# Blending scores as rows of 512 columns, and the slot block's scaling moved

## The diff under test

The scores are multiplied the other way round: `av`, repeated in 32 columns, is the stationary operand, and 512 columns of `apart` move, so that a score comes out as a row, the same in 32 partitions; the two batches of a pair times two halves of the nodes fill four groups of 32 partitions. ScalarE takes the exponential of all 128x512, four transposes bring the values back to nodes on partitions, and VectorE reads every 32nd column. The transposes stand behind the next pair's "h" transposes. For the first pairs, the hidden matmuls and the tanh of pair 1 are put ahead of the transposes and the copy of neighbour pair 2. The slot block scales no tile; `blend_pairs` scales all eight tiles of each pair.

```diff
@@ -2023,9 +2023,6 @@
                     dve.wait_ge(rounded, 2)
                     dve.tensor_tensor(hyp.picks[F:P, :], pick_all[F:P, :], pick_hi[F:P, :], ALU.subtract)
 
-SCALED = 5
-
-
 def hypergraph_layer(nc, m, g, d):
 
     name = "hyp"
@@ -2289,11 +2286,6 @@
                     dve.wait_ge(picked, k + 2)
 
                 dve.reciprocal(coef_sum[:], coef_sum[:]).then_inc(inverted, 1)
-                dve.wait_ge(inverted, 1)
-                dve.wait_ge(share_added, count * NT + 1)
-                for t in range(SCALED):
-                    row = m.h[:, t, :, :]
-                    dve.tensor_tensor(row, row, along(coef_sum, t), ALU.mult)
                 dve.wait_ge(folded, 1)
                 folds = m.ps_misc[:, 1, :]
                 for r in range(2):
@@ -2329,6 +2321,7 @@
         apart = sb("apart", [P, 2, N])
         norm_t = sb("norm_t", [P, N])
         first = sb("first", [P, QB, NT, 2])
+        score_exp = sb("score_exp", [P, HALF])
         mean, var = sb("mean", [P, QB, NT, 2]), sb("var", [P, QB, NT, 2])
         sq = m.marks[:].rearrange("p (t b f) -> p t b f", b=2, f=F)
 
@@ -2336,6 +2329,7 @@
         turn_ready, turn_copied = sem("turn_ready"), sem("turn_copied")
         hid, tanhed, parted, scored, exped = (
             sem("hid"), sem("tanhed"), sem("parted"), sem("scored"), sem("exped"))
+        score_turned, score_taken = sem("score_turned"), sem("score_taken")
         differed, added = sem("differed"), sem("added")
         centred, squared, var_ready, std_ready = (
             sem("centred"), sem("squared"), sem("var_ready"), sem("std_ready"))
@@ -2358,8 +2352,8 @@
             n = min(3, NT - 3 * i)
             return m.ps_score[:, i // 2, i % 2 * HALF:i % 2 * HALF + n * width].rearrange("p (t c) -> p t c", c=width)
 
-        def score_bank(q):
-            return m.ps_low[:, 2, q * 2 * NT:(q + 1) * 2 * NT]
+        score_rows = m.ps_low[:, 3, :]
+        score_cols = m.ps_low[:, 2, :].rearrange("p (t k c r) -> p c t k r", t=4, k=2, c=2)[:, :, :, :, 0]
 
         def turn_at(kind, q):
             return TURNS.index((kind, q))
@@ -2402,10 +2396,19 @@
                     pe.wait_ge(exped, q)
                 for k in range(2):
                     pe.wait_ge(parted, 2 * q + k + 1)
-                    for t in range(NT):
-                        ins = pe.matmul(score_bank(q)[:, 2 * t + k:2 * t + k + 1], apart[:, k, t * P:(t + 1) * P],
-                                        av[:], start=True, stop=True)
+                    for c in range(2):
+                        row = (2 * k + c) * 32
+                        ins = pe.matmul(score_rows[row:row + 32, :], av[:].to_broadcast([P, 32]),
+                                        apart[:, k, half(c)], start=True, stop=True)
                     ins.then_inc(scored, 1)
+
+            def turn_scores(q):
+                pe.wait_ge(exped, q + 1)
+                if q:
+                    pe.wait_ge(score_taken, q)
+                for t in range(4):
+                    ins = pe.transpose(m.ps_low[:, 2, t * P:(t + 1) * P], score_exp[:, t * P:(t + 1) * P], m.ident[:])
+                ins.then_inc(score_turned, 1)
 
             def project(q):
                 pe.wait_ge(turn_copied, turn_at("z", q) + 1)
@@ -2421,8 +2424,9 @@
             find_hidden("h", 0)
             score(0)
             turn("h", 1)
+            turn_scores(0)
+            find_hidden("h", 1)
             turn("n", 2)
-            find_hidden("h", 1)
             turn("n", 3)
             find_hidden("n", 2)
             find_hidden("n", 3)
@@ -2430,6 +2434,8 @@
                 score(q)
                 if q + 1 < QB:
                     turn("h", q + 1)
+                turn_scores(q)
+                if q + 1 < QB:
                     find_hidden("h", q + 1)
                 turn("z", q - 1)
                 project(q - 1)
@@ -2458,8 +2464,9 @@
 
             def exp_scores(q):
                 act.wait_ge(scored, 2 * q + 2)
-                act.activation(first[:, q, :, :], score_bank(q).rearrange("p (t k) -> p t k", k=2), ACT.Exp,
-                               scale=-1.0).then_inc(exped, 1)
+                if q:
+                    act.wait_ge(score_turned, q)
+                act.activation(score_exp[:], score_rows, ACT.Exp, scale=-1.0).then_inc(exped, 1)
 
             def square(q):
                 act.wait_ge(centred, q + 1)
@@ -2483,8 +2490,8 @@
             bend("h", 0)
             exp_scores(0)
             copy("h", 1)
+            bend("h", 1)
             copy("n", 2)
-            bend("h", 1)
             copy("n", 3)
             bend("n", 2)
             square(0)
@@ -2507,9 +2514,9 @@
             link = Chain(dve, step)
 
             def scale(q):
-                h = m.h[:, SCALED:NT, 2 * q:2 * q + 2, :]
-                dve.tensor_tensor(h, h, coef_inv[:, SCALED:NT, 2 * q:2 * q + 2].unsqueeze(3)
-                                  .to_broadcast([P, NT - SCALED, 2, F]), ALU.mult).then_inc(h_scaled, 1)
+                dve.tensor_tensor(pair(m.h, q), pair(m.h, q),
+                                  coef_inv[:, :, 2 * q:2 * q + 2].unsqueeze(3).to_broadcast([P, NT, 2, F]),
+                                  ALU.mult).then_inc(h_scaled, 1)
 
             def part(q):
                 for k in range(2):
@@ -2529,8 +2536,10 @@
 
             def blend(q):
                 f, x, n = first[:, q, :, :], pair(m.x, q), pair(neighbours, q)
-                dve.wait_ge(exped, q + 1)
-                link(dve.tensor_scalar(f, f, 1.0, None, ALU.add))
+                dve.wait_ge(score_turned, q + 1)
+                dve.tensor_scalar(f.rearrange("p (c t) k -> p c t k", c=2), score_cols, 1.0, None, ALU.add)\
+                   .then_inc(score_taken, 1)
+                dve.wait_ge(score_taken, q + 1)
                 link(dve.reciprocal(f, f))
                 dve.wait_ge(differed, q + 1)
                 link(dve.scalar_tensor_tensor(
```

## The program it belongs to

```python
def attn_scores(f):
    return jnp.tanh(f @ fcW + fcb) @ av
...
g = jnp.einsum('bne,benf->bnf', coefs1, all_he)
pair = jnp.stack([industry, g], axis=2)
coefs2 = jax.nn.softmax(attn_scores(pair), axis=-1)
out = jnp.einsum('bnk,bnkf->bnf', coefs2, pair)
```

## The kernel as it stood

| what | value |
|---|---|
| median of 3 runs (2292.72 to 2299.33) | 2296.45 us |
| the profiled execution: its own time, its span | 2295.11 us, 2293.1 us |
| busy in the span: PE, DVE, ACT, POOL | 2056.0, 2023.3, 1409.4, 931.0 us |
| blend_pairs, start to the last row read | 327.0 to 412.4 us |
| granted clock of TensorE, 325 to 345 us; 345 to 410 us | 0.50; 0.67 to 0.68 of full |
| score matmuls (L2406), the four pairs: start, length | 336.92, 6.99; 362.04, 6.99; 380.73, 4.09; 396.53, 3.63 us |
| hidden matmuls (L2395) of a neighbour pair at 354.80 us, x8 | 1.99 us |
| exponential of 128x512 from PSUM (L2193), mean | 688 ns |
| VectorE tensor_tensor of 128x1024 (L2527), one | 1.22 us |
| matmuls of 32x64 tiles (L338): x18432, mean of one, busy in all | 383 ns, 576.2 us |

### Its profile

How to read it: one execution, slowest core, us unless ns; L and a number is a source line. 1 busy time by engine, 2 the same in 40 slices (tenths; PEclk the granted TensorE clock), 3 DMA queues, 4 the chain that set the end, 5 groups by cost and what they waited for, 6 DMA issues and landing times. The chain is left out here.

```text
span 2293.1 us, 61373 instructions
## 1 busy us (share of the span) xinstructions
PE 2056.0 (90%) x26446; PEld 1358.4 (59%) x26446; DVE 2023.3 (88%) x2717; ACT 1409.4 (61%) x2188; POOL 931.0 (41%) x534
## 2 busy tenths in 40 slices
PE   6888878578687799999999999999999999998786
PEld 5655445345476466666666666666666666665564
DVE  7578876499657699999999999999999999999995
ACT  4422235499621467766767666776667676676774
POOL 2259960146400244444444444444444444432221
PEclk9999976588888799999999999999999999999998
DMA  3000000535101321021110211201210200123432
GB/s 127 1 1 0 0 0 1 101 58 76 30 1 18 85 53 37 22 57 39 43 43 31 52 35 39 53 25 39 53 44 30 57 30 30 34 57 65 71 66 47
DMA packets 176818, 94.73 MB, mean 41 GB/s; under 512 B 158552, under 2 KB 163864, under 8 KB 176432
## 3 DMA queue, kind: packets, MB, share of 16 engines
q1 hardware_dynamic: 176560, 90.94, 18.1%
HBM read 80.09 MB, written 10.83 MB: 40 GB/s over the span
## 5 line engine op out<-in xcount | busy, mean ns | idle before, releaser
L535 ACT ACTIVATE x_sb<-x_sb,hid_neg_max 128x1024 f32<-128x1024 f32 x576 | 661.6, 1153 | 286.6 <-DVE hid_neg_max L450 286.4
L459 DVE STREAM_TRANSPOSE hid_weights_t<-x_sb 128x1024 f32<-128x1024 f32 x576 | 710.0, 1233 | 2.7 <-ACT x_sb L535 2.3
L450 DVE CUSTOM_DVE_ANT_0 x_sb<-ps_score,adj_mask,row_scale 128x1024 f32<-128x1024 f32 x512 | 636.7, 1244 | 16.9 <-PE ps_score L318 15.9
L338 PE MATMUL ps_low<-hid_weights_t,hid_x_rep 32*64 32x256 f32 x18432 | 576.2, 383 | 11.7 <-ACT hid_share L565 11.3
L318 PE MATMUL ps_score<-hid_y_hi,hid_xs 128*128 128x512 f32 x1152 | 522.9, 454 | 32.4 <-DVE hid_neg_max L450 27.1
L338 PEld LDWEIGHTS ps_low<-hid_weights_t,hid_x_rep 32*64 32x64 f32 x18432 | 391.9, 132 | 171.0 <-issue 100.1
L318 PE MATMUL ps_score<-hid_y_lo,hid_xs 128*128 128x512 f32 x1152 | 458.1, 398 | 0.0
L645 POOL TENSOR_TENSOR hid_z<-hid_z,hid_inv_cols 128x1024 f32<-128x1024 f32 x64 | 194.0, 3031 | 552.5 <-ACT hid_z L543 552.5
L318 PEld LDWEIGHTS ps_score<-hid_y_hi,hid_xs 128*128 128x128 f32 x1152 | 217.7, 189 | 257.9 <-issue 155.2
L318 PEld LDWEIGHTS ps_score<-hid_y_lo,hid_xs 128*128 128x128 f32 x1152 | 219.2, 190 | 44.0 <-issue 15.0
L637 POOL TENSOR_TENSOR hid_y_wide<-hid_y_wide,hid_y_hi 128x1024 f32<-128x1024 f32 x64 | 153.8, 2403 | 194.3 <-ACT hid_y_wide L526 194.3
(11 more groups left out here) (363 smaller groups left out, 3059.6 us busy)
## 6 DMA issues: line engine op xcount, KB each, us to landing
hid_inv_cols<-hid_inv_rows SPq DMA_DIRECT2D x64, 512.0 KB, 3.7
hid_x_rep<-hid_row_space SPq DMA_DIRECT2D x64, 256.0 KB, 5.7
gat_x_rep<-gat_row_space SPq DMA_DIRECT2D x32, 256.0 KB, 5.7
gat_e_wide<-gat_e_space SPq DMA_DIRECT2D x8, 512.0 KB, 6.5
marks<-hid_mark_rows SPq DMA_DIRECT2D x8, 512.0 KB, 5.2
x_sb<-in_x SPq DMA_DIRECT2D x4, 512.0 KB, 5.8
hyp_neighbours<-in_adj SPq DMA_DIRECT2D x4, 512.0 KB, 6.6
edge_adj_high<-in_adj SPq DMA_DIRECT2D x4, 512.0 KB, 9.1
```

Source lines behind the costliest of these rows:

```text
L338: ins = pe.matmul(m.ps_low[c * F:(c + 1) * F, a, 0:NT * Q], x_rep[a * Q:(a + 1) * Q, batch_of(g) % 2, b, :], weights_t[a * Q:(a + 1) * Q, ...
L450: dve.tensor_tensor_reduce(ring[:, i % RING, :], m.ps_score[:, i % 2, :], mask, scale, HUGE, ALU.add, ALU.min, neg_max[:, g % 2, t:t + 1]) ...
L459: dve.transpose(weights_t[:, g % 2, :, t, :], ring[:, i % RING, :].rearrange("p (b j) -> p b j", j=Q)).then_inc(tile_turned, 1)
L535: act.activation(ring[:, i % RING, :], ring[:, i % RING, :], ACT.Exp, scale=-1.0, bias=neg_max[:, g % 2, t:t + 1], accum_out=row_sum[:, g ...
```

## On the chip

Run time stayed within half a per cent, down by 0.24%.

The changed kernel takes 2290.61 us (median of 9 runs, 2288.39 to 2293.29); the kernel before, run beside it, takes 2297.21 us. The ratio is 0.9976, with a 95% interval of 0.9966 to 0.9986: about 5.5 us, 0.24%, are gained. The profiled execution took 2292.31 us, its span is 2290.3 us.

A forecast was written before the change was run, and what follows sets the result against it. In a stretch of about 90 us, TensorE and ScalarE were taken to set the pace in turn. Scale and pair terms summed to -3.3 us, the clock added -1.2, so 2296.45 - 4.5 gave 2292.0 us, range 2286 to 2298.

The forecast's parts named there:

- taking the scaling out of the slot block: Slot block: 7.65 us of VectorE freed, but ScalarE's tanh ends the block later, so nothing gained.
- The first, larger scale: Blending, ahead of the first transposes: the scale grows from 0.49 to about 1.22 us, +0.7 us.
- The score burst: Scores of pairs 0 and 1: 6.99 us each becomes 3.8 at half clock, 3.2 us less a pair.
- Pair 0: Blending: shorter scores, some 0.9 us given back as neighbour pair 2's copy stands behind two tanhs; -2.3 us.
- Pair 1: Blending: keeps about 3.0 us of the shorter scores, exponential hidden under the next "h" transposes; -3.0 us.
- Pair 2: Blending: scores took 4.1 us and ScalarE's table loads end about as late; -0.5 us.
- Pair 3: Blending's end: exponential waits for its table load, then longer exponential, transposes and a hop in the chain; +1.8 us.
- The clock: TensorE: denser matmuls may bring full clock sooner, hidden matmuls then 1.99 instead of 3.78 us; put at -1.2 us.
- The rival: Scores: four column groups do not overlap, no burst saving, about +3.5 us, 2300 us; slower by over 0.3% given 0.06.

## Looking back

### Why the prediction was right about the sum and wrong about its terms

The main cause of the gain is that the scores are made as rows, in a shorter burst of matmuls, in place of columns. With score rows as the only change the kernel took 0.9955 of the time before; with the new order of pair 1 and the scaling moved into blending, but the old score columns, it took 1.0001. The scores' 32 narrow instructions a pair took 7.0, 7.0, 4.1 and 3.6 us; the eight wide ones take 3.1, 1.1, 1.1 and 1.1, and TensorE's clock stands higher behind them (0.76 in place of 0.64 of full from the scores of pair 0 to those of pair 1).

The predicted 2292.0 us lies 1.4 us from the measured 2290.61, and faster within 0.3% was called the likeliest. The sum came close in part by luck: 4.5 us less were predicted, and 5.5 measured by the ratio, 6.0 from the first scale of blending to its last copy in the traces, but the errors of its terms, 1.0 to 1.5 us for each pair, partly cancel. By terms, where a pair's stretch runs from its score matmuls to those of the next pair (for pair 3, to the last copy), and the measured stretches contain the clock, which the prediction counted apart:

- That taking the scaling out of the slot block frees nothing there held. The time from its reciprocal to the first scale was 10.7 us with the scaling put back and 11.0 without it. The first, larger scale was put at +0.7 us and cost 0.5 to 0.7.
- The score burst, put at 3.8 us at half clock and 3.2 us less a pair, is the term that was mis-sized. The prediction took the burst of the hidden matmuls, whose two tiles of 64 rows overlap. The scores have four groups of 32 columns, and eight such instructions took 1.06 us at full clock against 1.99 for the hidden matmuls. The Trainium skill, in "TensorE: Matmul & The Clock Gate", section "Measured speedup vs the span model", gives three column tiles of 32 at 512 columns a measured speedup of 2.38. The trace agrees that such tiles overlap: eight instructions over the whole array would take 3.8 us, an estimate from the 0.48 us that each took elsewhere in this kernel, 3.6 times the 1.06 us.
- Pair 0, predicted -2.3, came to -3.8: 3.9 from the burst alone.
- Pair 1, predicted -3.0, came to -1.6. The exponential was to hide under the next pair's transposes; here it began 2.9 us after they had ended, when ScalarE's table load was done, and the copy for the hidden matmuls of pair 2 stood behind it. So of the 5.9 us by which the burst was shorter, 3.3 reached those hidden matmuls. The projection behind them then ran at half clock, 3.73 us for 2.07, and gave 1.7 us back.
- Pair 2, predicted -0.5, came to -1.8: the copy behind ScalarE's table load came 1.1 us earlier after the scores, and part of the hidden matmuls ran at full clock (3.0 us for 3.8).
- Pair 3, predicted +1.8, cost 0.8: the exponential of 0.60 us, the transposes of 0.66 and the step on to VectorE put the blending 1.0 us later after the scores, and 0.3 of it came back behind.
- The clock, put at -1.2 us, did rise sooner, but it went both ways: 1.8 us were gained in the hidden matmuls of pair 1, 1.4 were lost in those of the neighbour pairs, 1.7 in the projection.
- The rival, four column groups that do not overlap and so save nothing, is excluded: eight instructions took 1.06 us, while 256 instructions of 512 columns over the whole array, elsewhere in the kernel, were busy for 121.8 us, 0.48 us each.

What the prediction did not see is that the other two parts, the larger scaling in blending and the new order of pair 1, together seem to cost part of the gain. The whole change ran at 0.9976 and, in a second set of runs, 0.9988 of the time before. With the scaling put back into the slot block it was 0.9954, with the old order put back 0.9957, with both 0.9955, so that by these figures undoing either one was enough. The stretch from the first scale to the last copy took 87.8 and 86.2 us with the whole change (two executions), and 82.9, 85.5 and 82.8 in those three. Of the larger scaling 0.7 us are plain work ahead of the first transposes. The rest lies between the scores of pair 0 and those of pair 1, where the granted clock was 0.74 to 0.76 with the whole change and 0.92 with score rows alone. With the new order the copy of the neighbour pair also waits behind two tanhs, and the next transposes stood 2.1 us for it. Why the clock falls sooner with these two parts is not shown: each is one or two traces, and the times were taken on different chips.

### What to carry to other kernels

A product with one vector is worth turning round when TensorE's next work waits behind its narrow matmuls: with the vector as stationary operand, its copies in column groups, and long moving rows, a pair's scores took 1.06 us at full clock where 32 instructions of one column took 3.6 us at full clock and 7.0 at half. Price such a burst by a measured row with the same number of groups, not by one with fewer. Test the parts of a change one by one, since here one part alone gave about 10 us where the three together gave 3 to 5.5, and compare the stretch itself, as the same code elsewhere, in the slot loop, took 17.0 us in one execution and 20.0 in another.

### What the runs showed of the hardware that was not expected

- The matmul of one column is not cheap: 218 ns for each recorded instruction at half clock (6.99 us by 32) and 113 to 122 at full (3.63 us by 32; 1.95 us by 16 with wide matmuls added ahead of them). The burst of 4.09 us ran at a granted clock of 0.87. Eight instructions of 512 columns in four groups took 1.06 us at full clock, and four of them, in two groups, 1.92 us at half.
- The same first pass of the slot loop took 17.0 us at full clock, and 20.0 and 18.6 us in two executions of the changed kernel, the first of them with its first part at half; the instructions are the same up to there.
- Wide score matmuls added beside the narrow ones left the clock no higher: 0.62 of full from the scores of pair 0 to those of pair 1, where it was 0.64. In their place they were followed by full clock 2.8 to 5.4 us after the scores began, in five traces; with narrow ones it came 11.9 to 19.7 us after, in three. TensorE was busy throughout the 6.98 us of narrow matmuls in pair 0 of the kernel before, at 0.50. Why the clock rises sooner behind the wide ones is not shown.
